# A head's projections in another order: rope part ahead, norm matmuls behind more work, filler two steps shorter, last weights loaded in three parts

**Trace summary.** How to read it: one execution, slowest core, us unless ns; L and a number is a source line. 1 busy time by engine, 2 the same in 40 slices (tenths; PEclk the granted TensorE clock), 3 DMA queues, 4 the chain that set the end, 5 groups by cost and what they waited for, 6 DMA issues and landing times.

```text
span 1694.1 us, 29032 instructions; the slowest of 8 cores (1684.3 to 1695.0 us)
## 1 busy us (share of the span) xinstructions
PE 1505.0 (89%) x10065; PEld 797.8 (47%) x10065; DVE 658.0 (39%) x1241; ACT 543.5 (32%) x931; POOL 239.7 (14%) x404
## 2 busy tenths in 40 slices
PE   1687999999998999989989998999986999999985
PEld 1343444444454555555555555555553444444442
DVE  4543222221344333344333344334412454455543
ACT  2333211110034554544545454555560111111110
POOL 1111243300111111211111212111120000000000
PEclk9797999999999999999999999999997999999996
DMA  9630022234572102121101212101079133233211
GB/s 221 174 117 1 13 38 38 44 84 89 96 121 42 33 12 44 35 42 33 34 19 35 42 35 42 32 11 36 20 120 225 35 109 108 95 125 125 100 50 74
DMA packets 92921, 116.37 MB, mean 69 GB/s; under 512 B 70640, under 2 KB 74864, under 8 KB 86128
## 3 DMA queue, kind: packets, MB, share of 16 engines
q1 hardware_dynamic: 80448, 75.58, 14.8%
q0 software_dynamic: 12336, 38.94, 14.0%
HBM read 115.70 MB, written 29.36 MB: 86 GB/s over the span
## 4 chain that ended last, share of the span: by engine, by line
PE 69%; DVE 10%; DMA 7%; DVEq 5%; issue 4%; ACT 3%; SPq 0%; POOL 0%; ACTq 0%; POOLq 0%
PE PS L504 19%; PE PS L664 13%; PE PS L588 8%; PE PS L686 5%; PE PS L708 5%; PE PS L688 5%; PE PS L630 3%; DMA AB<-kr_spill 3%; PE PS L599 3%; PE PS L658 2%; DMA attn_spill<-AB 2%; DVEq L951 2%; PE PS L653 2%; DMA AB<-x 2%; DVE AB L914 1%
## 5 line engine op out<-in xcount | busy, mean ns | idle before, releaser
L1071 ACT ACTIVATE AB<-PS,AF 128x512 bf16<-128x512 f32 (+3 forms) x640 | 396.4, 625 | 339.7 <-PE PS L688 320.6
L504 PE MATMUL PS<-AB 128*128 128x512 bf16 x1536 | 339.8, 384 | 5.4 <-ACT AB L973 5.4
L664 PE MATMUL PS<-AB 128*128 128x512 bf16 x1152 | 314.8, 382 | 5.3 <-DVE AB L898 4.9
L686 PE MATMUL PS<-AB 128*128 128x512 bf16 (+3 forms) x640 | 223.6, 349 | 26.4 <-ACT AB L1071 25.6
L588 PE MATMUL PS<-AB 128*128 128x512 bf16 x1024 | 232.2, 381 | 14.1 <-DMA AB<-attn_spill 14.1
L504 PEld LDWEIGHTS PS<-AB 128*128 128x128 bf16 x1536 | 151.7, 99 | 193.2 <-issue 17.9
L708 PE MATMUL PS<-AB 128*128 128x129 bf16 x2176 | 230.4, 221 | 4.5 <-POOL AB L452 4.5
L708 PEld LDWEIGHTS PS<-AB 128*128 128x128 bf16 x2176 | 167.7, 98 | 132.9 <-issue 22.5
L688 PE MATMUL PS<-AB 128*128 128x512 bf16 (+3 forms) x640 | 223.6, 349 | 0.0
L452 POOL TENSOR_TENSOR AB<-AB 128x128 bf16<-128x128 bf16 x256 | 120.5, 478 | 647.3 <-ACT AB L1071 646.2
L664 PEld LDWEIGHTS PS<-AB 128*128 128x128 bf16 x1152 | 111.6, 98 | 131.7 <-issue 11.3
(11 more groups left out here) (100 smaller groups left out, 1095.9 us busy)
## 6 DMA issues: line engine op xcount, KB each, us to landing
AB<-x SPq DMA_DIRECT2D x17, 1024.0 KB, 5.3
AF<-x SPq DMA_DIRECT2D x15, 1024.0 KB, 7.4
AB<-wab POOLq DMA_DIRECT2D x24, 512.0 KB, 5.7
out<-AB SPq DMA_DIRECT2D x9, 1024.0 KB, 4.7
AB<-ow POOLq DMA_DIRECT2D x16, 512.0 KB, 22.6
attn_spill<-AB SPq DMA_DIRECT2D x64, 128.0 KB, 2.0
out<-AF SPq DMA_DIRECT2D x7, 1024.0 KB, 4.4
AB<-qbn POOLq DMA_DIRECT2D x16, 384.0 KB, 6.7
```

What stands on the lines that cost most here:

```text
L504: m = e.matmul(PB(2 + u % NU), B(weight_at(n) + 128 * k, 128), B(O_LN1 + 2048 * k + 512 * g, 512), start=(k == 0), stop=(k == 15), skip_gr ...
L664: m = e.matmul(PB(bank), B(w + 128 * k, 128), B(O_QLAT + 2048 * k + 512 * part, 512), start=(k == 0), stop=(k == size - 1), skip_group_che ...
L686: e.matmul(PB(st % 2, o, w), B(A_KN + 2048 * b + 128 * j, 128), B(A_QN + 2048 * b + q0, w), start=True, stop=False, skip_group_check=True)
L1071: e.activation(B(A_P + 512 * (st % NP) + o, w), PB(st % 2, o, w), ACT.Exp, bias=F(F_NB + h % 2, 1), scale=SCALE).then_inc(S["exp_act"], 1)
```

**Starting point.**

| what | value |
|---|---|
| time, median of 3 runs | 1699.48 us (1698.13 to 1699.51) |
| the profiled execution's own time | 1696.84 us |
| spans of its eight cores | 1684.3 to 1695.0 us |
| TensorE (PE) matmuls busy | 1505.0 us, 89% of the span |
| VectorE (DVE) / ScalarE (ACT) / GpSimd (POOL) busy | 658.0 / 543.5 / 239.7 us |
| 485 to 1245 us (the heads): PE busy, granted clock | 692.0 of 760 us, 0.99 |
| 1245 to 1290 us (last head, start of the output stage): PE busy, granted clock, DMA share | 28.9 of 45 us, 0.80, 0.96 |
| v projection matmuls (L658), 16 to a group | 1024, 76.1 us busy |

**Reference program.**

```python
x = x + attn(layernorm(x))
x = x + ffn(layernorm(x))

# attn
q  = rmsnorm(x @ q_a_w) @ q_b_w                 # per head: 128 "nope" + 64 "rope" columns
kv = rmsnorm(kv_raw[..., :512]) @ kv_b_w        # per head: k_nope 128, v 128
k_rope = kv_raw[..., 512:]                      # 64 columns per head
scores = einsum('bqhd,bkhd->bhqk', q, k) * scale
probs  = softmax(where(causal, scores, min))
out    = einsum('bhqk,bkhd->bqhd', probs, v).reshape(...) @ o_w

# ffn
sc = h @ Wr.T; g = top-2 softmax gates over 32 experts
hU = einsum('bth,shr->btsr', h, U)
out = einsum('bts,btsr,srh->bth', g, hU, V) * (0.9 + 0.2 * (g @ sigmoid(attr @ Wa)))
```

**Change tried.**

- In a head's list of projection groups the q rope groups come right behind kn, ahead of all qn; nk stays behind the first qn group; nq comes behind three v groups instead of one.
- The filler table ends with step 36 of a head's 40 steps instead of step 38.
- A head's first score matmul waits for the evictions of q and k, no longer for that of nq.
- The last loads, so far all issued by GpSimd ahead of the last head's masks, are issued in three parts, behind the last mask of the last head's query groups 0, 1 and 2: first Wr and the four o_w blocks, then U, then V.

```diff
--- before.py
+++ after.py
@@ -204,7 +204,7 @@
     qn = [("qn", h, t) for t in range(4)]
     v = [("v", h, t) for t in range(4)]
     nk, nq = [("nk", h, 0)], [("nq", h, 0)]
-    order = kn + qn[:1] + nk + qn[1:] + qr + v[:1] + nq + v[1:]
+    order = kn + qr + qn[:1] + nk + qn[1:] + v[:3] + nq + v[3:]
     size = {"kn": (4, 216), "qn": (12, 216), "qr": (12, 216), "v": (16, 57), "nk": (8, 110),
             "nq": (8, 110)}
     return [(kind, at, t, *size[kind]) for kind, at, t in order]
@@ -212,12 +212,17 @@
 
 GROUPS = [proj_groups(h) for h in range(NH)]
 G_BASE = [sum(len(g) for g in GROUPS[:h]) for h in range(NH + 1)]
-LAST_FILL = 38
+LAST_FILL = 36
 
 
 def place(h, kind):
 
     return G_BASE[h] + max(n for n, g in enumerate(GROUPS[h]) if g[0] == kind)
+
+
+def ready(h):
+
+    return max(place(h, "qn"), place(h, "kn"), place(h, "qr") if h < NH - 1 else 0) + 1
 
 
 def fill_table(h):
@@ -432,18 +437,6 @@
                 if h + 2 < NH:
                     e.wait_ge(S["pj_pe"], G_BASE[h + 1])
                     pool_load_head(e, h + 2)
-                if h == NH - 1:
-                    e.wait_ge(S["pj_pe"], G_BASE[NH])
-                    for k in range(12, 16):
-                        e.dma_start(B(ow_at(k), 2048), ow[128 * k:128 * (k + 1), :]).then_inc(
-                            S["wow"], 16)
-                    e.dma_start(B(P_WR, 512), wrt).then_inc(S["wffn"], 16)
-                    for k in range(2):
-                        e.dma_start(B(P_UA + 4096 * k, 4096),
-                                    ua[:, 4096 * k:4096 * (k + 1)]).then_inc(S["wffn"], 16)
-                    for k in range(2):
-                        e.dma_start(B(P_VA + 4096 * k, 4096),
-                                    va[:, 4096 * k:4096 * (k + 1)]).then_inc(S["wffn"], 16)
                 for n, (qg, j, r) in enumerate(STEPS):
                     if j >= 4 * qg:
                         st = NS * h + n
@@ -451,6 +444,22 @@
                         dg = B(A_P + 512 * (st % NP) + 128 * r, 128)
                         e.tensor_tensor(dg, dg, B(O_KEEP, 128), ALU.mult).then_inc(
                             S["mask_rdy"], 1)
+                    if h == NH - 1 and j == 4 * qg + 3 and qg < 3:
+                        pool_load_last(e, qg)
+
+        def pool_load_last(e, part):
+
+            if part == 0:
+                e.wait_ge(S["pj_pe"], G_BASE[NH])
+                e.dma_start(B(P_WR, 512), wrt).then_inc(S["wffn"], 16)
+                for k in range(12, 16):
+                    e.dma_start(B(ow_at(k), 2048), ow[128 * k:128 * (k + 1), :]).then_inc(
+                        S["wow"], 16)
+                return
+            off, src = (P_UA, ua) if part == 1 else (P_VA, va)
+            for k in range(2):
+                e.dma_start(B(off + 4096 * k, 4096), src[:, 4096 * k:4096 * (k + 1)]).then_inc(
+                    S["wffn"], 16)
 
         def pool_load_block(e, n):
 
@@ -678,7 +687,7 @@
             qg, j, r = STEPS[n]
             b = h % 2
             if n == 0:
-                e.wait_ge(S["pj_ev"], place(h, "nq") + 1)
+                e.wait_ge(S["pj_ev"], ready(h))
             if st >= 2:
                 e.wait_ge(S["exp_act"], st - 1)
             o, w = 128 * r, 512 - 128 * r
```

**After the run.** Run time went down by 1.7%.

The changed kernel took 1668.6 us (median); measured beside it, the kernel before took 1698.1 us. The ratio is 0.9828 (95% interval 0.9816 to 0.984): 29.5 us, or 1.7%, faster.

The account below looks back on a forecast made before the run. The prediction took TensorE as the limit while the heads run, with its waits to be won back: 20 us gained less 8 us lost, zero at the end, a gain of 12 us to 1687.5 us, between 1670 and 1703.

Parts of the forecast that it names:

- the 20 us that were counted for the order: TensorE's waits for squares before the norm matmuls: 29 us becomes 9, a gain of 20 us.
- the shorter filler: Steps 37 to 39 of a head have no filler left to cover late exps: 0.5 us a head, 8 us lost.
- the end: After the heads, later loads in parts let early stores through but meet the last store: zero, give or take 5 us.
- the 29.1 us of waits for the squares: TensorE's waits, while the heads run, for the squares that the norm matmuls read: 29.1 us.
- a wait of 0.6 us a head that was to appear before the third v group: Third v group needs the first's bank, whose eviction stands behind the squares on VectorE: about 0.6 us a head kept.
- nq: 15 waits, most of the 29.1 us: The other heads' 15 nq groups make up most of 29.1 us; with three v groups ahead nq no longer waits.
- the late exps: TensorE's 25.5 us of waits for exps stay, as ScalarE still stops for the bound behind nq.
- the bound's stop comes nearer the head's end: ScalarE's stop behind nq moves nearer the head's end, uncovered in steps 37 to 39: 0.5 us a head added.
- the mask's 3.7 us: Mask behind all load issues frees 3.7 us, but TensorE idled 13.2 us for attention rows anyway: nothing counted.
- The other side: Wait moves to third v group, last steps cost 1 us a head, last store 5 us longer: about 1705 us; slower 0.17.

**Why the gain was two and a half times the forecast.**

**The main cause.** The order of the projection groups made the kernel faster, and the other parts of the change, taken together, made it slower. With the new order alone, put into the kernel before, the time fell by 2.6% (ratio 0.974, 0.9717 to 0.9763). With the old order put back into the changed kernel it rose by 0.6% over the time before. The order takes the squares of k and q, which VectorE makes for two small norm matmuls (nk for k, nq for q), out of TensorE's way: 29 to 37 us of waits before these matmuls, by core, go to none.

**The step that failed: the 20 us that were counted for the order.** The forecast gain of 12 us was 20 us for the order, less 8 us for the shorter filler (the pieces of the next head's projections that TensorE works off between a head's steps), and nothing for the end. The 20 us were the 29.1 us of waits for the squares, less a wait of 0.6 us a head that was to appear before the third v group. With the order alone the kernel took 44 us less (1659.4 against 1703.5 us), and the heads became 41.1 us shorter. One cause was missing from the step, and two of its sizes were wrong.

First, the cause. The prediction spoke of nq: 15 waits, most of the 29.1 us. That is what they are (1.19 us each, 17.9 us), but the rest is nk, about which it said nothing, and which it still counted as gone. That this part came out was luck: it is the rope groups, moved ahead of nk, that freed it. With nq alone moved behind more work, six waits of up to 3.1 us stayed on one core (11.1 us), those of nk; with the rope groups alone moved ahead of nk, fourteen waits of 1.2 us stayed (16.6 us), those of nq. The first change gave 1.3%, the second 1.5%. What nk waited for is no matmul. Its squares need the k rope rows, which are loaded from DRAM during the same head. One such place in the kernel before, by engines (start us, us, engine, line, idle before it and its releaser):

```profile
540.42 0.27 PE L686 MATMUL PS<-AB 128*128 128x256 bf16 x1
540.53 0.27 PE L688 MATMUL PS<-AB 128*128 128x256 bf16 x1
...
541.98 1.23 DVE L914 TENSOR_TENSOR AB<-AB 128x2048 bf16<-128x2048 bf16 x1 [5.78 <-DMA AB<-kr_spill]
543.13 1.22 DVE L915 TENSOR_TENSOR AB<-AB 128x2048 bf16<-128x2048 bf16 x1
...
544.49 0.61 PE L670 MATMUL PS<-AB 128*32 128x512 bf16 x8 [3.69 <-DVE AB L915]
```

VectorE sat 5.78 us on the load, squared for 2.5 us, and TensorE waited 3.69 us at nk. The load took 8.32 us here and 6.14 us two heads on, where TensorE waited as well; in the head after that one it took 4.58 us, and TensorE did not wait at nk. In the changed kernel VectorE still waits for these loads (44.7 us in all on one core, 37.7 us before), but nk stands behind two rope groups and comes at step 15 of a head instead of 9 (the last head has no rope groups), so nk no longer shows it. Once it reached TensorE by another way: a q matmul waited 2.37 us for its PSUM bank, whose eviction stood behind the squares. No run issues these loads earlier; that they are what nk waited for is read from the trace. The list of waits names the last releaser only, here the second square; the load stands one step further back, in the chain.

Second, the wait that was to appear did not. The third v group was to wait for the PSUM bank of the first, whose eviction stands behind the squares, 0.6 us a head, 9 us. In 15 heads no v matmul (L667) waits at all in the changed kernel. It does in the first head, whose projections run back to back with nothing between them:

```profile
473.40 1.05 PE L667 MATMUL PS<-AB 128*128 128x128 bf16 x16 [2.00 <-DVE AB L909]
```

In the other heads a v group isn't one block of 1.2 us but is spread by the filler table, seven or eight matmuls a step, over some two steps of 1.1 us with scores and probability by v matmuls between them; the distance was sized by the filler's own time and not by the time that passes.

Third, a wait costs more than its length, by the clock. Right behind the wait of 3.69 us above, in stretches of 2 us (the column before the DMA share is the granted clock):

```profile
542.00:544.00 2.00, 0.00 (x0) 0.00 (x0) 2.00 (x2) 0.00 (x0) 0.00 (x0) 1.00 0.00 0
544.00:546.00 2.00, 1.06 (x14) 0.49 (x14) 1.93 (x5) 0.29 (x1) 0.00 (x0) 0.94 0.00 0
546.00:548.00 2.00, 1.79 (x7) 0.91 (x8) 0.40 (x1) 0.07 (x1) 0.42 (x1) 0.50 0.32 74
548.00:550.00 2.00, 2.00 (x9) 0.86 (x8) 0.00 (x0) 0.69 (x1) 0.00 (x0) 0.70 0.00 0
```

The clock falls to 0.50, 1.2 GHz, and is back at 1.00 from 550 us. The Trainium skill ("TensorE: Matmul & The Clock Gate", "What's actually happening") says that a gate passes either half or all of the pulses by how busy TensorE was just before; the 0.50 after the wait agrees. In stretches of 20 us, core 3 of the kernel before shows three under 1.00 ahead of the last head, which are 5.4 us of full speed lost; with the order alone it shows none there. These are they, with that core's norm waits from 440 to 1300 us:

```profile
540.00:560.00 20.00, 16.46 (x108) 8.59 (x109) 6.73 (x10) 7.77 (x13) 2.58 (x5) 0.91 0.06 14
740.00:760.00 20.00, 17.57 (x117) 9.03 (x116) 7.39 (x11) 8.39 (x14) 2.83 (x4) 0.91 0.27 60
940.00:960.00 20.00, 17.83 (x119) 9.38 (x116) 8.85 (x13) 8.15 (x14) 6.25 (x12) 0.91 0.42 80
```

```profile
PE PS L670 <- DVE AB L915: 33.1, 25, 3.2
```

For this core the sum closes: gone are 33.1 us of norm waits, 4.6 us of exp waits (25.6 to 21.0), 5.4 us of clock and 3.6 us of waits before the q matmuls, and new are 2.5 us before the v matmuls of the first head. That makes 44.2 us, and its heads are 43.3 us shorter. On the other seven cores the same terms come within some 3 us of what the heads gained (32.0 to 45.2 us). Two of these terms the prediction had left out: its list of waits began at 480 us and missed 3.0 us in the first head, and the late exps, which it left as they were, fell by some 4.7 us with the order alone.

**The filler two steps shorter was rightly forecast as a loss.** The prediction took off 8 us for steps 37 to 39 without work to cover the exps. With the filler put back to step 38 the heads are 9.3 us shorter, and the kernel took 0.9744 of the time before instead of 0.9828. It costs a little in every head. ScalarE's first activation for the bound on the scores comes once a head, so its starts give the heads' periods; here with the filler to step 36 and, in the second block, to step 38:

```profile
575.13 0.20 ACT L1090 ACTIVATE AF<-AF 32x1 f32<-32x1 f32 x1 [2.30 <-DVE AF L937]
...
769.78 0.20 ACT L1090 ACTIVATE AF<-AF 32x1 f32<-32x1 f32 x1 [2.93 <-DVE AF L937]
```

```profile
571.89 0.20 ACT L1090 ACTIVATE AF<-AF 32x1 f32<-32x1 f32 x1 [2.13 <-DVE AF L937]
...
764.01 0.20 ACT L1090 ACTIVATE AF<-AF 32x1 f32<-32x1 f32 x1 [2.48 <-DVE AF L937]
```

Four heads take 194.65 us against 192.12 us, 0.63 us a head, and 205.62 us in the kernel before (578.75 to 784.37 us). About half of it stands in the lists of waits. On core 1, 440 to 1300 us, first the filler to step 36, then to step 38:

```profile
PE PS L695 <- ACT AB L1080: 25.9, 24, 2.1
```

```profile
PE PS L695 <- ACT AB L1080: 21.2, 24, 1.7
```

The rest is read from one head only. First the filler to step 36 (core 4), then to step 38 (core 0):

```profile
673.42 0.32 PE L695 MATMUL PS<-AB 128*128 128x384 bf16 x1 [1.43 <-ACT AB L1080]
...
675.08 0.49 PE L717 MATMUL PS<-AB 128*128 128x129 bf16 x3
675.67 0.38 PE L695 MATMUL PS<-AB 128*128 128x512 bf16 x1
```

```profile
671.38 0.33 PE L717 MATMUL PS<-AB 128*128 128x129 bf16 x3
672.81 0.38 PE L695 MATMUL PS<-AB 128*128 128x512 bf16 x1 [1.10 <-ACT AB L1080]
```

Both pay the stop of ScalarE for the bound (1.43 and 1.10 us). With filler to step 38 it falls on the head's boundary and is the same gap as that of the last, diagonal blocks. With filler to step 36 it falls ahead of step 37, and the boundary has a gap of its own: three probability by v matmuls that start at 675.08 us would be through in 0.17 us at the spacing of the groups of four (0.22 us), yet the next score starts at 675.67 us. No line of waits shows this gap, since the list takes a matmul's modelled end for its end. So it is not that the bound's stop comes nearer the head's end, as the prediction also had it: with filler to step 38 nq stands at step 36 instead of 33, nearer still, and the stop costs less there. The Trainium skill ("Perfetto Trace Analysis", "Identifying the Most-Contended Engine") warns that TensorE's busy share is no good measure of how near it is to its peak. That holds here, though the Trainium skill there has pipelined matmuls look smaller in a trace, and these three look longer, 0.49 us busy.

**The end was rightly counted as zero, and the mask's 3.7 us rightly not counted.** Attention rows come back when the loads are through, whoever waits meanwhile: on core 4 the first output matmul starts 49.7 us after the first of the last loads is issued in the kernel before (1240.69 to 1290.34 us) and 48.5 us after it in the changed one (1210.52 to 1259.00 us); in all eight kernels of this case the median of the cores lies between 47.9 and 50.9 us. The three parts traded a mask wait and longer heads for idle time before the output projection: with the loads put back in one part, heads and idle time come to 816.4 us instead of 814.0 us, and the ratio of 0.9811 overlaps that of the whole change. What the early first score is worth wasn't run by itself. The order alone (0.974) and the whole change with filler to step 38 (0.9744), which differ by it and by the loads, took the same time.

**The other side.** The way to a slower kernel, that the wait only moves from nq to the third v group, came about in the first head alone: 2.5 us before nq there became 2.5 us before v matmuls. The terms named for it, no gain from the order, 1 us a head and 5 us at the end, add up to about 1720 us and not to the 1705 us that was given.

**What to carry to other kernels.**

When an engine that works in order waits for a short side chain, look behind the named releaser for what the chain itself waited for, and split the wait by which instruction pays it: here one line held two groups with two causes, each worth about as much as the other. Size the work to put in between by elapsed time, with all that is interleaved, and not by the filler's own time. End filler where the other engine's stops fall together, not before: two small gaps that were one cost 0.6 us in each of 15 heads here.

**What the hardware showed that was not expected.**

TensorE's clock fell behind short waits, though not behind each of them. In the changed kernel, core 4, TensorE waited 2.37 us up to 543.68 us, and ran the next 4 us at a granted 0.56 and 0.59:

```profile
542.00:544.00 2.00, 0.32 (x2) 0.22 (x3) 1.93 (x4) 0.00 (x0) 0.00 (x0) 1.00 0.07 17
544.00:546.00 2.00, 2.00 (x9) 0.77 (x7) 0.03 (x1) 0.58 (x1) 0.00 (x0) 0.56 0.22 48
546.00:548.00 2.00, 2.00 (x8) 0.82 (x7) 0.88 (x2) 0.44 (x2) 0.00 (x0) 0.59 0.00 0
```

In the kernel before it fell on core 4 behind waits of 3.69, 3.01 and 1.98 us and stayed at 1.00 behind others of 1.92 and 1.94 us; on core 1 it was 0.57 from 744 to 748 us, behind a wait of 1.40 us and a second one of 0.5 us. The waits of 1.2 us before nq left it at 1.00: with the rope groups alone moved, where fourteen of them a core stay, no core shows a stretch of 20 us under 1.00 from 480 to 1200 us. The other surprise is how long a store of 128 KB takes beside large loads: 31.14 us before, 14.67 us for the last store after, and 2.52 us in the kernel before once the loads had landed.
